# Attention on one chip: one step without products at a new pair of heads, and the join of the maxima moved from VectorE to GpSimd

**Profile.** One profiled execution on the slowest core, in us unless ns is written; L12 is line 12 of the kernel. 1 busy time (PEld: TensorE's weight loads), 2 busy tenths in 40 slices (PEclk: granted clock), 3 DMA queues, 4 the chain that ended last, 5 costly groups with the idle time before them and its releaser, 6 DMA issues.

```text
span 205.9 us, 4831 instructions; the slowest of 8 cores (204.6 to 205.9 us)
## 1 busy us (share of the span) xinstructions
PE 191.7 (93%) x1754; PEld 75.1 (36%) x1755; DVE 177.2 (86%) x239; ACT 165.1 (80%) x328; POOL 85.3 (41%) x172
## 2 busy tenths in 40 slices
PE   6998899999899899989998998999899989989992
PEld 6864632345233223223332332333233323322351
DVE  4768579888899999999999999999999999935822
ACT  3187624326999999999999999999999999999952
POOL 1640392376414175219414821762294148212003
PEclk9999999999999999999999999999999999999998
DMA  5853459960050404314140000000000000000001
GB/s 122 172 176 69 105 155 298 272 143 3 4 115 14 105 4 117 84 48 99 35 115 4 0 17 3 1 13 4 0 4 19 0 1 3 16 0 17 5 0 51
DMA packets 12780, 12.43 MB, mean 60 GB/s; under 512 B 2484, under 2 KB 11796, under 8 KB 12756
## 3 DMA queue, kind: packets, MB, share of 16 engines
q1 hardware_dynamic: 11588, 11.88, 22.3%
q0 software_dynamic: 1024, 0.11, 0.4%
q10 hardware_dynamic: 144, 0.13, 0.2%
HBM read 7.16 MB, written 4.19 MB: 55 GB/s over the span
## 4 chain that ended last, share of the span: by engine, by line
PE 67%; DVE 9%; ACT 8%; issue 7%; DMA 3%; SPq 3%; POOL 2%; POOLq 0%; ACTq 0%; DVEq 0%
PE psO L912 25%; PE psM L835 15%; PE psE L891 11%; DVE pmax L558 7%; ACT probs L714 5%; PE psO L776 3%; PE psE L860 3%; ACT x L703 2%; SPq L289 2%; DMA qM<-m_rows 2%; PE psO L867 2%; PE psE L769 2%; DMA kM<-k_slots 1%; PE psO L860 1%; PE psM L759 1%
## 5 line engine op out<-in xcount | busy, mean ns | idle before, releaser
L558 DVE TENSOR_REDUCE pmax<-psM 128x1 f32<-128x1024 f32 x128 | 148.3, 1218 | 5.8 <-PE psM L835 4.9
L714 ACT ACTIVATE probs<-psE 128x512 f32<-128x512 f32 x244 | 130.8, 599 | 4.8 <-PE psE L891 1.9
L912 PE MATMUL psO<-probs,v_aug 128*30 128x256 f32 (+1 forms) x1016 | 81.2, 392 | 4.8 <-ACT x L703 4.6
L891 PE MATMUL psE<-qM,kM 51*128 51x512 bf16 x244 | 50.7, 379 | 1.2 <-ACT probs L714 1.1
L835 PE MATMUL psM<-kM,qM 48*128 48x512 bf16 x256 | 49.9, 386 | 1.5 <-DMA kM<-k_slots 1.3
L437 POOL DMA_DIRECT2D qM<-m_rows x32 | 18.0, 565 | 44.3 <-ACT m_rows L679 44.1
L912 PEld LDWEIGHTS psO<-probs,v_aug 128*30 128x30 f32 x1016 | 19.9, 106 | 39.8 <-issue 26.1
L835 PEld LDWEIGHTS psM<-kM,qM 48*128 48x128 bf16 x256 | 12.3, 92 | 53.2 <-issue 29.3
L891 PEld LDWEIGHTS psE<-qM,kM 51*128 51x128 bf16 x244 | 21.3, 94 | 15.0 <-ACT probs L714 8.3
L403 POOL CAST m_parts<-rowmax 128x4 bf16<-128x4 f32 x16 | 2.9, 183 | 29.1 <-DVE rowmax L564 26.2
L686 ACT ACTIVATE hs<-psE,w_ffn 128x512 f32<-128x512 f32 x6 | 4.0, 686 | 7.7 <-PE psE L860 4.7
(11 more groups left out here) (124 smaller groups left out, 159.0 us busy)
## 6 DMA issues: line engine op xcount, KB each, us to landing
kM<-k_slots SPq DMA_DIRECT2D x32, 96.0 KB, 2.7
qM<-q_slots SPq DMA_DIRECT2D x16, 96.0 KB, 2.7
k_slots<-parts SPq DMA_DIRECT2D x4, 336.0 KB, 3.7
x<-in_x SPq DMA_DIRECT2D x4, 256.0 KB, 5.2
k_slots<-parts SPq DMA_DIRECT2D x4, 224.0 KB, 3.7
w_ffn<-in_w_ffn SPq DMA_DIRECT2D x1, 834.0 KB, 9.6
qM<-m_rows POOLq DMA_DIRECT2D x32, 3.0 KB, 1.7
k_slots<-parts SPq DMA_DIRECT2D x4, 112.0 KB, 4.1
```

Source lines behind the costliest of these rows:

```text
L558: dve.tensor_reduce(pmax[:, h % 2, qt, c:c + 1], psM[:, m % 2, :, :], AX.XY, ALU.max).then_inc(m_done, 1)
L714: act.activation(probs[:, n % NPB, :], ring(n), ACT.Exp).then_inc(exp_done, 1)
L891: pe.matmul(ring(n), kM[rows, h, s * P:(s + 1) * P], qM[rows, h, :], start=True, stop=True).then_inc(scores_ready, 1)
L912: mm = pe.matmul(psO[32 * g:32 * g + VROWS, qs], v_aug[:, key_tile(s, n % 2), h // 2, w0:w0 + VROWS], probs[:, n % NPB, qs], start=first a ...
```

**Starting point.**

| | before |
|---|---|
| time, median of 3 (lowest to highest) | 208.31 us (208.14 to 208.64) |
| the profiled execution | 207.84 us, span of its slowest core 205.9 us |
| busy, share of the span | PE 93%, DVE 86%, ACT 80%, Pool 41% |
| granted TensorE clock, by core | 0.995 to 1.0 |

**Computes.**

```python
xn = layernorm(x)                        # x: (2, 2048, 128) f32
q = split_heads(xn @ q_w.T + q_b, 16) / sqrt(8)
k = split_heads(xn @ k_w.T + k_b, 16)
v = split_heads(xn @ v_w.T + v_b, 16)
scores = einsum('bhqd,bhkd->bhqk', q, k)
attn = softmax(scores)                   # over 2048 keys, minus the row's maximum
ctx = einsum('bhqk,bhkd->bhqd', attn, v)
attention = merge_heads(ctx) @ out_w.T + out_b
# ffn: hidden relu layer with 8 low-rank experts, gated by the two best scores
out = x + attention + ffn(xn)
```

**Modification.** At the fourth step of each new pair but the first (`new_pair`) PE makes no products; in the next step it makes the whole block, 512 queries at once. The rows of the odd head that follows (`visit`, `read_rows`) come one step later there, in that next step. DVE's `join` is gone: Pool joins the halves itself at the head of `cut`, by one `tensor_scalar` of 128x1 for each of the four query tiles, and DVE's wait for it counts four a head. PE's wait for the copied rows stands ahead of the products of the step after each visit.

```diff
@@ -101,9 +101,23 @@
     return t + STEPS + LEAD if t + STEPS + LEAD < NMAX else None
 
 
+def new_pair(t):
+
+    return t >= 2 * STEPS and (t - PV_LAG) % (2 * STEPS) == 0
+
+
 def due_at(t):
 
-    return divmod(t - PV_LAG, 2) if t >= PV_LAG else None
+    if t < PV_LAG or new_pair(t):
+        return None
+    u, i = divmod(t - PV_LAG, 2)
+    return (u, slice(0, TQ)) if new_pair(t - 1) else (u, slice(i * TQ // 2, (i + 1) * TQ // 2))
+
+
+def visit_at(t):
+
+    h, s = divmod(t, STEPS)
+    return h + 1 if h + 1 < H and s == VISIT + (h > 0 and h % 2 == 0) else None
 
 
 def ring_order():
@@ -397,7 +411,11 @@
             def cut(h):
 
                 i = h % 2
-                pool.wait_ge(rowmax_ready, h + 1)
+                for qt in range(GT):
+                    pool.wait_ge(m_done, NBLK * h + GT + qt + 1)
+                    pool.tensor_scalar(rowmax[:, i, qt:qt + 1], pmax[:, i, qt, 0:1], pmax[:, i, qt, 1:2], None,
+                                       ALU.max).then_inc(rowmax_ready, 1)
+                pool.wait_ge(rowmax_ready, GT * (h + 1))
                 if h >= 2:
                     pool.wait_ge(visited, h - 1)
                 pool.tensor_copy(m_parts[:, i, 0, :], rowmax[:, i, :]).then_inc(cut_step, 1)
@@ -554,19 +572,11 @@
                 c, qt = divmod(n, GT)
                 dve.wait_ge(m_ready, m + 1)
                 if n == 0 and h >= 2:
-                    dve.wait_ge(rowmax_ready, h - 1)
+                    dve.wait_ge(rowmax_ready, GT * (h - 1))
                 dve.tensor_reduce(pmax[:, h % 2, qt, c:c + 1], psM[:, m % 2, :, :], AX.XY, ALU.max).then_inc(m_done, 1)
-
-            def join(h):
-                dve.wait_ge(m_done, NBLK * (h + 1))
-                if h >= 2:
-                    dve.wait_ge(cut_ready, h - 1)
-                dve.tensor_reduce(rowmax[:, h % 2, :], pmax[:, h % 2, :, :], AX.X, ALU.max).then_inc(rowmax_ready, 1)
 
             for m in range(NMAX):
                 maxima(m)
-                if m % NBLK == NBLK - 1:
-                    join(m // NBLK)
 
             last = PAIRS - 2
             src, out = acc[last % 2], sums[last % 2]
@@ -712,8 +722,8 @@
                     if n >= NPB:
                         act.wait_ge(pv_done, (n - NPB) // PG + 1)
                     act.activation(probs[:, n % NPB, :], ring(n), ACT.Exp).then_inc(exp_done, 1)
-                    if half == 0 and s == VISIT and h + 1 < H:
-                        read_rows(h + 1)
+                    if half == 0 and visit_at(t):
+                        read_rows(visit_at(t))
                 if t == Y_STEP:
                     read_y()
             act.wait_ge(pv_done, PAIRS * 2 * (KT // PG))
@@ -896,8 +906,6 @@
                 h, i = divmod(u, KT // PG)
                 pe.wait_ge(exp_done, PG * (u + 1))
                 first, last = h % 2 == 0 and i == 0, h % 2 == 1 and i == KT // PG - 1
-                if i == 0 and qs.start and h + 1 < H:
-                    pe.wait_ge(m_rows_ready, h + 2)
                 if u == 0 and not qs.start:
                     pe.wait_ge(v_zeroed, 2)
                     pe.wait_ge(y_read, 1)
@@ -930,11 +938,12 @@
                 scores(2 * t + 1)
                 if t == Y_STEP:
                     second(FC - 1)
-                if due_at(t) is not None:
-                    u, i = due_at(t)
-                    products(u, queries[i])
-                    if s == VISIT and h + 1 < H:
-                        visit(h + 1)
+                if due_at(t):
+                    if visit_at(t - 1):
+                        pe.wait_ge(m_rows_ready, visit_at(t - 1) + 1)
+                    products(*due_at(t))
+                    if visit_at(t):
+                        visit(visit_at(t))
                 if t in A_AT:
                     project_pairs(*A_AT[t])
             products(NSTEP // 2 - 2, queries[1])
```

**Predicted.** It took DVE to bound the loop over heads, with ACT nearly as full. Six pairs at about +0.8 us gave +5, joins gone at the other heads -1: about +3.7 us, 212.0 us, range 206.5 to 214.5.

**After the run.** The edit cost 5.4% of the run time.

| | before | after |
|---|---|---|
| time, median of 4 (lowest to highest) | 208.31 us (208.14 to 208.64) | 219.70 us (219.18 to 220.19) |
| ratio, 95% interval | | 1.0537 (1.0509 to 1.0565) |
| the profiled execution, span of its slowest core | 207.84 us, 205.9 us | 219.99 us, 218.2 us |
| spans of all cores | 204.6 to 205.9 us | 214.7 to 218.2 us |

What follows compares the result with a forecast made beforehand.

Steps and rivals of the forecast that it cites:

- The wait at the visit: At the even head's visit in six pairs: Pool's chain, about 9.2 us against PE's 7.7, holds PE some 1.5 us.
- Per pair +1.5, less 0.64 no longer waited: Six pairs: PE held 1.5 us at the visit, 0.64 us wait for ACT's copy saved; about +0.8 us each, +5 together.
- Joins gone at the other heads, -1: Heads outside the six pairs: DVE no longer spends 0.16 us on each join, about 1 us saved.
- The other way that was named: Loop over heads: DVE's block in hand and ACT's ready scores absorb the stall; 2.6 us of joins come through, 206.0 us.

**Why the prediction was wrong.**

The prediction was 212.0 us with a range up to 214.5; 219.70 us was measured. The direction and the hold at the visit, which was forecast as the cause, were right. Two terms that were booked as savings were not there, the clock was left out, and the size was off by a factor of three (3.7 us forecast, 11.4 measured).

**The main cause: the chain of GpSimd (Pool) between two visits became the bound, and TensorE (PE) waits for it in each of six pairs.** A visit is PE's transpose of the cut maxima of one head. The chain runs from the odd head's visit through the copy of the rows by ScalarE (ACT), their sending, the sums of four groups and the cut to the visit of the even head. It was 8.2 us long within 8.97 us. The joins lengthened it to 9.5 us, and the step taken out shortened the time that PE needs for it to 7.87 us. PE stood 1.46 us at the visit, or the part of that which a wait for late rows had not already taken. With the same work but the cut ahead of the sums on Pool the kernel took 212.03 us instead of 219.70, and with two of the three additions left out 210.25 us. What stays there is in the main the wait for the rows of the odd head, which are sent a step later than before.

**The wait at the visit** was forecast at some 1.5 us and was 1.46: the chain was put at about 9.2 us and took 9.5, since four joins took 1.04 us and not about 0.8, and the gaps and the sending before them some 0.2 us more than before; the 0.25 us allowed for the wake and the weight load behind the cut were too much, as the visit began 0.05 us after it. PE's seven steps were put at 7.7 us and took 7.87 where nothing held it. So the visit came 1.64 us later than PE alone would have had it, 0.1 more than forecast. This step held.

**"Per pair +1.5, less 0.64 no longer waited": this step failed.** Before, PE stood 0.64 us for ACT's copy of the sums in the step in which the products of a new pair begin. Skipping the products there was booked as 0.64 us saved. But the next scores need a free bank, and that needs an exponential that stands behind the same copy on ACT (copy from 91.12, exponentials from 91.59 us). PE first waited 0.19 us for DVE. Then the second matmul of the scores waited 0.27 us for that exponential, and no longer overlapped the first: the products began 0.96 us behind the first scores (91.63 to 92.59), where an undisturbed step has 0.31 us (93.85 to 94.16). That is 0.65 us, as much as was to be saved. The two steps took 2.93 us before and 3.00 us after. The wait had moved, not gone; the stretch with one step more went from 9.77 to 10.95 us in full. With fewer additions, where neither Pool nor late rows held PE, a pair took 18.83 us, against 18.75 before. With the skipped step and its later visit as the only change the kernel took 211.82 us against 208.13 for the kernel before beside it, 3.7 us slower, in which late rows have their part. Without the 0.64 the sum for a pair would have been +1.5 us, and the mean pair grew by 20.46 - 18.87 = 1.59 us on a core at full granted clock.

**"Joins gone at the other heads, -1": this failed too, though it is small.** This is the time that VectorE (DVE) no longer spends on joining the maxima. By the busy time of its maxima, 118.6 of 120 us, it was taken as the bound. With the joins moved alone the kernel took 210.45 us, 1.0104 times the time before: the visit distance rose to 9.51 us, the other stretch stayed at 9.77, and no gain from DVE shows: its idle time went from 1.1 to 5.3 us. The time taken off it became idle time, since PE's waits set both stretches. The Trainium skill, GPSIMD Engine Reference, in its opening, calls GpSimd the wrong engine for ordinary elementwise arithmetic, with VectorE roughly twice as fast; here four operations on one number per partition took 1.04 us on GpSimd, and one on 128x8 had taken 0.16 us on VectorE. One operation of 0.26 us against 0.16 us is within that ratio, though they are not the same operation; the price here lies in their count, four in place of one.

**The clock was not in the sum.** On core 6, whose granted clock was 1.000, the span grew by 8.8 us over the slowest core before (205.9 to 214.7 us): 7.9 us in five whole pairs (102.28 against 94.37 us), 1.2 us in the first pair (19.90 against 18.73 us), where only the added step counts, and the rest of the program took 0.3 us less. On core 5 it grew by 12.3 us. The difference lies in two pairs, which took 21.93 and 21.75 us instead of 20.46. Windows of core 5 around the first (us, busy PE, weight loads, DVE, ACT, Pool with counts, granted clock, DMA share, GB/s):

```profile
99.00:103.62 4.62, 3.17 (x36) 0.92 (x33) 3.74 (x4) 3.17 (x6) 4.20 (x10) 1.00 0.50 103
103.62:106.00 2.38, 2.38 (x21) 0.75 (x25) 1.79 (x2) 2.09 (x5) 1.45 (x3) 0.91 0.08 20
106.00:109.00 3.00, 3.00 (x24) 0.46 (x16) 1.79 (x2) 1.81 (x4) 0.56 (x2) 0.50 0.09 27
109.00:112.00 3.00, 3.00 (x36) 0.87 (x32) 2.80 (x3) 2.55 (x5) 1.05 (x5) 1.00 0.68 171
```

The engine stands 1.46 us for Pool before 103.62 us, and the granted clock then falls to 0.50, the lower of its two levels (1.2 GHz instead of 2.4), for over 3 us, at a cost of 1.5 us. The profiled execution shows five such falls, on three cores; each begins 0.4 to 2.0 us behind a visit for which PE had waited 1.19 to 1.47 us, and most such visits are followed by none. The Trainium skill, TensorE: Matmul & The Clock Gate, Part 1, "What's actually happening", says that the throttled clock is the default and activity releases it, and its table names the same two levels; the trace agrees in the levels, and in that the falls come behind waits of PE.

Which cores are hit differs from one execution to the next; over the four executions cores with a granted clock of 1.000 had spans of 213.9 to 215.4 us, those with 0.984 had 217.6 to 218.4 us. The time is that of the slowest core, and each of the four executions had a slowest core at 0.984 to 0.987. Cores at 1.000 took 214.8 us on average, and 205.4 us in ten executions of the kernel before; the slowest cores averaged 217.9 and 206.4 us. So some 9.4 us of the loss need no fall of the clock, and about 2 us come from it.

That the wait at the visit brings the falls is likely from their count and was not shown. A mean granted clock under 0.993 stood at 16 of 32 cores in the changed kernel's executions, at none of 32 with the cut ahead of the sums, at 1 of 32 with the step skipped alone (its fall lay in the first 40 us), at 3 of 56 with fewer additions, and at 2 of 80 in the kernel before. With fewer additions and in the kernel before PE does not wait for Pool at the visit, so falls come without that too, only more rarely. A gap added to the kernel before, with nothing else changed, was not tried.

**The terms together.** Between the 3.7 us forecast and the 11.4 measured lie six times 0.64 us that was not saved (3.8 us), the 1 us of the joins, about 2 us by the clock, and six times 0.1 us or a little more of a longer hold. This makes some 7.5 of the 7.7 us, as an estimate from the numbers above.

**The other way that was named**, that the block of scores DVE has in hand covers the hold and its 2.6 us come through, to 206.0 us, did not happen: the block lasted for part of the gap only, and DVE's idle time rose from 1.1 to 12.0 us.

**Together the parts cost more than alone.** Pool's chain of 9.5 us against PE's 8.97 costs 0.54 us a pair (the joins moved alone), a chain of 8.3 against 7.87 costs 0.43 (the step skipped alone, in the pairs where the rows were not late), and 9.51 against 7.87 costs 1.64. Each part alone was half hidden by slack that the other one used up: 2.3 and 3.7 us alone, 11.4 together, about 2 of it by the clock.

**What to carry to other kernels.**

Before moving work to an engine that looks idle (Pool was busy for 41% of the span), follow its chain between the two points at which the busy engine meets it, and compare it with the time between them; here 0.75 us was left and the joins took more than that, while the same work ahead of the sums in Pool's order never held the visit (212.03 us in place of 219.70, though still 4.1 us behind the kernel before beside it). A wait that is stepped over is saved only if what comes next does not wait for the same cause: ask what else stands behind it on the engine that is late. Two changes that draw on one slack must be priced together.

**What the runs showed of the hardware that was not expected.**

Four GpSimd operations on 128x1, with nothing to wait for, took 1.04 us, some 0.26 us each, more than the 0.18 to 0.20 us of its copies and subtractions of 128x4. In the changed kernel waits of PE of 1.19 to 1.47 us were followed five times in one execution by over 3 us at half the granted clock, and most of them, on the same cores and on others, by none. With waits of at most 0.4 us at the visit (joins alone) all cores lay between 207.6 and 208.7 us.
